# Four graph-attention blocks on eight cores: the third block's softmax scale moves ahead of the transposes

## What was changed

In the third block the probabilities are multiplied by their row's scale on GpSimd, four heads (128x512) at a time, before TensorE transposes them. The product with `v` then gives the scaled heads with the features in partitions, as the output projection takes them, and ScalarE and VectorE split them straight from that PSUM bank. `heads_copy`, `turn_heads`, `heads` and `transpose_out` are gone for `k` 4 to 7. The lists of steps of all engines are in a new order, in all blocks; the first block's heads work as before.

```diff
     def transpose_probs(k, g, b):
-        pe.wait_ge(core.probs_ready, 6 * k + 3 * g + b + 1)
+        if k < PAIRS:
+            pe.wait_ge(core.probs_ready, 6 * k + 3 * g + b + 1)
+        else:
+            pe.wait_ge(core.probs_scaled, 6 * (k - PAIRS) + 3 * g + b + 1)
...
     def heads_product(k, g):
-        banks.claim(bank, core.heads_ready, 2 * k + g + 1)
+        if k < PAIRS:
+            banks.claim(bank, core.heads_ready, 2 * k + g + 1)
+        else:
+            banks.claim(bank, core.oT_low_ready, 2 * (k - PAIRS) + g + 1)
...
-    def transpose_out(k, g):
-        n = 2 * (k - PAIRS) + g
-        pe.wait_ge(core.heads_ready, 2 * k + g + 1)
-        bank = bank_oT(k, g)
-        banks.claim(bank, core.oT_low_ready, n + 1)
-        for c in range(CH):
-            mm = pe.transpose(ps[:, bank, c * P:(c + 1) * P], core.heads_out[:, g, c * P:(c + 1) * P], ident[:, :])
-        mm.then_inc(core.oT_done, 1)
...
     def exponentials(k, g, b):
         if k > 1 and b == 0:
-            act.wait_ge(core.heads_ready, 2 * (k - 2) + g + 1)
+            if k < PAIRS + 2:
+                act.wait_ge(core.heads_ready, 2 * (k - 2) + g + 1)
+            else:
+                act.wait_ge(core.row_scale_ready, 2 * (k - 2 - PAIRS) + g + 1)
...
     def out_high(k, g):
-        act.wait_ge(core.oT_done, n + 1)
+        act.wait_ge(core.pv_done, 2 * k + g + 1)
-        act.activation(core.oT_high[:, :, :].rearrange("p c q -> p (c q)"), ps[:, bank_oT(k, g), 0:D],
+        act.activation(core.oT_high[:, :, :].rearrange("p c q -> p (c q)"), ps[:, bank_pv(k, g), 0:D],
                        ACT.Copy).then_inc(core.oT_high_ready, 1)
...
     def out_low(k, g):
-        dve.tensor_tensor(core.oT_low[:, :, :].rearrange(flat), ps[:, bank_oT(k, g), 0:D],
+        dve.tensor_tensor(core.oT_low[:, :, :].rearrange(flat), ps[:, bank_pv(k, g), 0:D],
...
+    def scale_probs(k, g, b):
+        n = 2 * (k - PAIRS) + g
+        pool.wait_ge(core.row_scale_ready, n + 1)
+        four = core.probs[:, g, 4 * b:4 * b + 4, :]
+        pool.tensor_tensor(four, four, spread(core.row_scale[:, g, 4 * b:4 * b + 4], [P, 4, P]), ALU.mult).then_inc(
+            core.probs_scaled, 1)
```

An extract of TensorE's list in the third block:

```diff
     transpose_probs(4, 0, 2)
-    project_k(5, 2)
-    transpose_probs(4, 1, 0)
+    project_q(5, 2)
     heads_product(4, 0)
-    project_q(5, 2)
-    turn_heads(4, 0)
     project_v(5, 0)
     head_scores(5, 0)
     project_v(5, 1)
-    transpose_out(4, 0)
+    transpose_probs(4, 1, 0)
+    transpose_x(6, 0)
     transpose_probs(4, 1, 1)
```

More of the change, by code:

```diff
@@ L1355, in scalar_program @@
     exponentials(1, 0, 2)
+    exponentials(1, 1, 0)
+    q_out(2, 0)
     exponential(0, 0, 0)
-    normalise(1)
-    q_out(2, 0)
-    q_out(2, 1)
     probs_out(1, 0, 0)
@@ L1362, in scalar_program @@
     probs_out(1, 0, 2)
+    q_out(2, 1)
+    normalise(1)
+    split_high(4)
+    heads_copy(1, 0)
+    probs_out(1, 1, 0)
     q_out(2, 2)
-    split_high(4)
+    exponentials(1, 1, 1)
     h_out(0, 0, 1)
-    heads_copy(1, 0)
-    exponentials(1, 1, 0)
-    exponentials(1, 1, 1)
+    split_high(5)
+    probs_out(1, 1, 1)
     x_high(3, 0)
-    probs_out(1, 1, 0)
-    probs_out(1, 1, 1)
     x_high(3, 1)
@@ L1384, in scalar_program @@
     exponentials(2, 1, 1)
+    exponentials(2, 1, 2)
+    normalise(2)
+    h_out(1, 0, 0)
+    probs_out(2, 0, 0)
     probs_out(2, 0, 1)
-    normalise(2)
     probs_out(2, 0, 2)
-    exponential(0, 0, 1)
-    h_out(1, 0, 0)
+    heads_copy(2, 0)
     probs_out(2, 1, 0)
+    normalise(3)
+    h_out(1, 0, 1)
     probs_out(2, 1, 1)
-    heads_copy(2, 0)
+    q_out(3, 2)
+    split_high(6)
+    split_high(7)
     exponential(1, 0, 0)
-    split_high(6)
-    normalise(3)
-    exponentials(2, 1, 2)
-    q_out(3, 2)
-    h_out(1, 0, 1)
     relu(0, 0)
-    split_high(7)
     h_out(0, 1, 0)
@@ L1462, in scalar_program @@
     h_out(3, 1, 1)
+    exponentials(4, 0, 0)
+    exponentials(4, 0, 1)
+    exponentials(4, 0, 2)
+    exponential(3, 1, 1)
     normalise(10)
-    exponential(3, 1, 1)
-    exponentials(4, 0, 0)
     normalise(11)
-    exponentials(4, 0, 1)
+    x_high(5, 0)
+    split_high(12)
+    x_high(5, 1)
     normalise(12)
-    x_high(5, 0)
-    exponentials(4, 0, 2)
-    x_high(5, 1)
-    split_high(12)
-    split_high(13)
+    exponentials(4, 1, 0)
+    exponentials(4, 1, 1)
     q_out(5, 0)
     q_out(5, 1)
-    exponentials(4, 1, 0)
+    exponentials(4, 1, 2)
     probs_out(4, 0, 0)
@@ L1479, in scalar_program @@
     probs_out(4, 0, 2)
-    heads_copy(4, 0)
-    split_high(14)
     normalise(13)
     q_out(5, 2)
+    out_high(4, 0)
+    split_high(13)
+    split_high(14)
+    exponentials(5, 0, 0)
     probs_out(4, 1, 0)
-    exponentials(4, 1, 1)
-    exponentials(4, 1, 2)
-    out_high(4, 0)
     probs_out(4, 1, 1)
+    x_high(6, 0)
     normalise(14)
-    x_high(6, 0)
+    probs_out(4, 1, 2)
     x_high(6, 1)
-    probs_out(4, 1, 2)
-    exponentials(5, 0, 0)
-    heads_copy(4, 1)
+    out_high(4, 1)
     exponentials(5, 0, 1)
     exponentials(5, 0, 2)
+    normalise(15)
     exponentials(5, 1, 0)
-    out_high(4, 1)
     q_out(6, 0)
     q_out(6, 1)
-    normalise(15)
+    exponentials(5, 1, 1)
+    exponentials(5, 1, 2)
     probs_out(5, 0, 0)
@@ L1505, in scalar_program @@
     normalise(16)
-    heads_copy(5, 0)
     q_out(6, 2)
+    out_high(5, 0)
+    normalise(17)
     probs_out(5, 1, 0)
-    exponentials(5, 1, 1)
-    exponentials(5, 1, 2)
-    normalise(17)
+    probs_out(5, 1, 1)
     h_high3(4, 0, 0)
-    probs_out(5, 1, 1)
+    h_high3(4, 0, 1)
     probs_out(5, 1, 2)
-    h_high3(4, 0, 1)
-    heads_copy(5, 1)
-    out_high(5, 0)
     x_high(7, 0)
+    out_high(5, 1)
+    x_high(7, 1)
     exponentials(6, 0, 0)
-    x_high(7, 1)
     exponentials(6, 0, 1)
+    exponentials(6, 0, 2)
+    exponentials(6, 1, 0)
     m_high(4, 0, 0)
-    exponentials(6, 0, 2)
+    exponentials(6, 1, 1)
     q_out(7, 0)
-    exponentials(6, 1, 0)
-    out_high(5, 1)
     q_out(7, 1)
-    exponentials(6, 1, 1)
     q_out(7, 2)
+    exponentials(6, 1, 2)
+    split_high(15)
+    split_high(16)
     normalise(18)
-    split_high(15)
-    exponentials(6, 1, 2)
     m_high(4, 0, 1)
@@ L1535, in scalar_program @@
     normalise(19)
+    linear_copy3(4, 0, 0)
+    exponential3(4, 0, 0)
+    linear_copy3(4, 0, 1)
     probs_out(6, 0, 0)
@@ L1648, in scalar_program @@
     delta_out(5, 1, 1)
+    linear_copy3(6, 1, 0)
+    normalise(24)
     relu(7, 0)
@@ L1750, in largest @@
         if k > PAIRS + 1:
-            chain.wait(("row_scale", k - 2, g))
+            dve.wait_ge(core.row_scale_ready, 2 * (k - 2 - PAIRS) + g + 1)
         chain.done(dve.tensor_reduce(core.abs_max[:, k % 2, g, :], core.scores[:, g, :, :], AX_X, ALU.max,
@@ L2067, in vector_program @@
     k_out(1, 0)
+    heads_inverse(0, 0)
+    heads(0, 0)
     k_out(1, 1)
     k_out(1, 2)
-    heads_inverse(0, 0)
-    heads(0, 0)
-    heads_inverse(0, 1)
     add_residual(0)
@@ L2076, in vector_program @@
     v_out(1, 0)
+    heads_inverse(0, 1)
+    heads(0, 1)
+    v_out(1, 1)
     x_low(2, 0)
     x_low(2, 1)
-    v_out(1, 1)
-    heads(0, 1)
-    add_residual(1)
-    y_stats(1)
     score_max(1, 0, 0)
     score_max(1, 0, 1)
-    y_aggregate(1)
     score_max(1, 0, 2)
     score_max(1, 0, 3)
+    add_residual(1)
+    split_low(3)
+    maxima(0, 0, 0)
     score_max(1, 1, 0)
     score_max(1, 1, 1)
-    maxima(0, 0, 0)
     exp_bias(0, 0, 0)
+    y_stats(1)
+    y_aggregate(1)
+    score_max(1, 1, 2)
     k_out(2, 0)
+    k_out(2, 1)
+    deltas(0, 0, 0)
+    score_max(1, 1, 3)
+    k_out(2, 2)
     heads_inverse(1, 0)
-    score_max(1, 1, 2)
-    k_out(2, 1)
-    k_out(2, 2)
-    score_max(1, 1, 3)
-    split_low(3)
     v_out(2, 0)
+    split_low(4)
     linear_out(0, 0, 0, 0)
-    deltas(0, 0, 0)
-    split_low(4)
+    heads(1, 0)
+    add_residual(2)
+    y_stats(2)
     x_low(3, 0)
-    heads(1, 0)
     x_low(3, 1)
-    add_residual(2)
-    denominator(0, 0, 0)
-    inverse_squared(0, 0, 0)
-    linear_out(0, 0, 0, 1)
     score_max(2, 0, 0)
@@ L2112, in vector_program @@
     score_max(2, 0, 2)
+    linear_out(0, 0, 0, 1)
     score_max(2, 0, 3)
-    y_stats(2)
-    heads_inverse(1, 1)
     score_max(2, 1, 0)
     score_max(2, 1, 1)
+    k_out(3, 0)
+    k_out(3, 1)
     score_max(2, 1, 2)
     score_max(2, 1, 3)
-    k_out(3, 0)
-    k_out(3, 1)
-    split_low(5)
-    v_out(2, 1)
-    heads(1, 1)
-    k_out(3, 2)
-    y_aggregate(2)
     maxima(0, 0, 1)
     exp_bias(0, 0, 1)
+    heads_inverse(2, 0)
+    k_out(3, 2)
+    split_low(5)
+    y_aggregate(2)
+    v_out(2, 1)
@@ L2129, in vector_program @@
+    heads_inverse(1, 1)
+    heads(1, 1)
+    masked_delta(0, 0, 0)
+    add_residual(3)
+    linear_out(0, 0, 0, 2)
+    y_stats(3)
     deltas(0, 0, 1)
-    masked_delta(0, 0, 0)
+    denominator(0, 0, 0)
+    inverse_squared(0, 0, 0)
     denominator(0, 0, 1)
-    linear_out(0, 0, 0, 2)
+    linear_out(0, 0, 1, 0)
     join(0, 0, 0)
-    linear_out(0, 0, 1, 0)
     linear_out(0, 0, 1, 1)
```

(330 more changed lines are left out.)

868 lines of the change are left out of this document (394 added, 474 removed).

## The computation

```python
x = _layernorm(x + L0(x, adj, ...))          # masked attention, 12 heads
x = _layernorm(x + L1(x, adj, ...))          # two graph layers
x = _layernorm(x + L2(x, adj, adj, ...))     # below
x = _layernorm(x + L3(x, adj, ...))          # two graph layers

def L2(x, spatial_encoding, edge_encoding, Wq, Wk, Wv, bv, Wo):
    q = (x @ Wq.T).reshape(b, n, 12, 32)
    k = (x @ Wk.T).reshape(b, n, 12, 32)
    v = (x @ Wv.T + bv).reshape(b, n, 12, 32)
    scores = einsum('bqhd,bkhd->bhqk', q, k) * scale + bias   # bias = 2 adj
    # a row whose scores are all zero gives zero
    p = nan_to_num(softmax(where(row_nonzero, scores, -inf)))
    out = einsum('bhqk,bkhd->bqhd', p, v).reshape(b, n, 384)
    return out @ Wo.T + bo
```

## The kernel as it stood

| what | value |
| --- | --- |
| time, median of 3 runs | 416.99 us (415.75 to 417.35) |
| the profiled execution's own time | 416.66 us |
| its span, slowest core | 414.9 us |
| spans of the 8 cores | 410.8 to 414.9 us |
| granted TensorE clock, mean by core | 0.979 to 0.990 of full |
| busy: TensorE, VectorE, ScalarE, GpSimd | 391.9, 310.5, 234.7, 185.6 us |

### Profiler output for the unedited kernel

The page is one execution under the profiler, slowest core; times in us unless marked ns, Lnnn a source line. Parts: engine busy times, 40 slices in busy tenths (PEclk is TensorE's granted clock), DMA queues, the critical chain, the costliest instruction groups (busy, mean ns, idle before and its releaser), DMA issues.

```text
span 414.9 us, 9601 instructions; the slowest of 8 cores (410.8 to 414.9 us)
## 1 busy us (share of the span) xinstructions
PE 391.9 (94%) x3218; PEld 360.2 (87%) x3218; DVE 310.5 (75%) x1173; ACT 234.7 (57%) x729; POOL 185.6 (45%) x311
## 2 busy tenths in 40 slices
PE   5899999999999999999999999999999999999870
PEld 4789899989998998999998989998999999999750
DVE  2262778568888987978998988778766764689886
ACT  3358698739724633322638888749784453353542
POOL 2122330535434475457736440140615371763986
PEclk8789999999999999999999999999999999999996
DMA  6996032100310000211010530010100000000112
GB/s 152 242 127 180 2 99 83 57 2 3 114 58 2 2 0 0 62 54 58 1 59 2 129 103 2 2 57 3 58 2 2 13 2 2 13 2 1 40 39 77
DMA packets 15216, 19.75 MB, mean 48 GB/s; under 512 B 1344, under 2 KB 15168, under 8 KB 15168
## 3 DMA queue, kind: packets, MB, share of 16 engines
q1 hardware_dynamic: 15168, 19.14, 17.1%
HBM read 17.57 MB, written 1.57 MB: 46 GB/s over the span
## 4 chain that ended last, share of the span: by engine, by line
PE 84%; DVE 3%; POOL 3%; DMA 3%; issue 2%; ACT 2%; SPq 1%; DVEq 0%; ACTq 0%; POOLq 0%
PE psum L103 20%; PE psum L105 18%; PE psum L104 18%; PE psum L571 5%; PE psum L668 5%; PE psum L563 3%; DMA v_bias<-in_L_gnn_bv_dram 3%; PE psum L582 3%; PE psum L638 3%; PE psum L630 2%; PE psum L725 2%; PE psum L591 1%; PE psum L515 1%; PE psum L600 1%; POOL y_rstd L2785 1%
## 5 line engine op out<-in xcount | busy, mean ns | idle before, releaser
L1198 ACT ACTIVATE probs<-scores,neg_max 128x128 f32<-128x128 f32 x192 | 74.4, 397 | 10.5 <-DVE neg_max L1743 10.5
L103 PE MATMUL psum<-high,hT_low 128*128 128x384 f32 x192 | 69.3, 361 | 0.0
L105 PE MATMUL psum<-high,hT_high 128*128 128x384 f32 x192 | 64.6, 336 | 0.0
L104 PE MATMUL psum<-low,hT_high 128*128 128x384 f32 x192 | 64.5, 336 | 0.0
L1743 DVE CUSTOM_DVE_ANT_0 scores<-psum,edge_bias 128x128 f32<-128x128 f32 x192 | 42.5, 285 | 10.3 <-issue 5.7
L103 PE MATMUL psum<-xT_high,low 128*128 128x256 f32 x144 | 44.4, 308 | 3.2 <-DVE low L1687 2.8
L104 PE MATMUL psum<-xT_low,high 128*128 128x256 f32 x144 | 41.7, 289 | 0.0
L2820 POOL TENSOR_TENSOR z<-z,gain 128x384 f32<-128x384 f32 x28 | 29.3, 1050 | 27.7 <-DVE z L1924 16.0
L105 PE MATMUL psum<-xT_high,high 128*128 128x256 f32 x144 | 41.6, 289 | 0.0
L103 PE MATMUL psum<-hT_high,low 128*128 128x256 f32 x144 | 41.5, 288 | 0.1
L104 PE MATMUL psum<-hT_low,high 128*128 128x256 f32 x144 | 40.1, 279 | 0.0
(11 more groups left out here) (162 smaller groups left out, 1113.3 us busy)
## 6 DMA issues: line engine op xcount, KB each, us to landing
out_dram<-x SPq DMA_DIRECT2D x8, 192.0 KB, 1.9
x<-in_x_dram SPq DMA_DIRECT2D x1, 1152.0 KB, 18.2
raw<-in_L_gnn_WlT_dram SPq DMA_DIRECT2D x2, 576.0 KB, 6.5
raw<-in_L_gnn_WsT_dram SPq DMA_DIRECT2D x2, 576.0 KB, 6.2
raw<-in_L_gnn_WrT_dram SPq DMA_DIRECT2D x2, 576.0 KB, 4.5
raw<-in_L_gnn_W_leftT_dram SPq DMA_DIRECT2D x2, 576.0 KB, 5.4
raw<-in_L_gnn_W_rightT_dram SPq DMA_DIRECT2D x2, 576.0 KB, 3.9
raw<-in_L_gnn_W_linT_dram SPq DMA_DIRECT2D x2, 576.0 KB, 6.1
```

The costliest lines, as they stand in the source:

```text
L103: pe.matmul(out, sl, mh, start=(i == 0), stop=False)
L104: pe.matmul(out, sh, ml, start=False, stop=False)
L105: last = pe.matmul(out, sh, mh, start=False, stop=(i == n - 1))
L1198: ins = act.activation(core.probs[:, g, pos, :], core.scores[:, g, pos, :], ACT.Exp, scale=-1.0, bias=core.neg_max[:, g, pos:pos + 1], acc ...
```

## Forecast, written ahead of the run

The prediction took TensorE to bound the kernel where the change acts. It summed 417.0 - 5.5 (transposes) + 1 (new gaps) - 1 (new order), about 411.5 us, and predicted 411.4 us, range 407.5 to 415.0.

## Measured

Faster: a run takes 0.8% less time than it did.

| what | before | changed |
| --- | --- | --- |
| time, median of 6 runs each, same chip | 416.56 us (415.75 to 417.58) | 412.81 us (411.72 to 413.94) |
| ratio to before | | 0.992, interval 0.9899 to 0.994 |
| the profiled execution's own time | 416.66 us | 411.72 us |
| spans of the 8 cores | 410.8 to 414.9 us | 404.3 to 410.0 us |
| busy: TensorE, VectorE, ScalarE, GpSimd | 391.9, 310.5, 234.7, 185.6 us | 386.5, 308.0, 232.5, 211.6 us |

The account below looks back on a forecast made before the run.

Parts of the forecast that it names:

- 5.5 us saved, from the transposes' share of the chain of waits: Third block: removing head-product turns and scaled-head transposes saves 2.9 and 2.6 us of the 220 to 335 us chain.
- The handoffs, eight ScalarE copies and eight VectorE products as slack: Third block: these and a round of handoffs between heads product and output projection lie beside a full TensorE, counted as slack.
- At most 1 us of new gaps from GpSimd: Third block: GpSimd products stand between exponentials and transposes; TensorE has other work meanwhile, so at most 1 us of gaps.
- 1.35 us for each GpSimd product, 32 us in all: Third block: 24 GpSimd products of 128x512 at 1.35 us each, some 32 us over about 110 us.
- 1 us won back by the new order, late in the fourth block: Late fourth block: the new order may win about 1 us back from the gaps there.
- The rival: GpSimd's in-order 32 us make TensorE wait 1 us per graph, 8 against 5.5 saved: about 419.5 us; slower: chance 0.07.

## Review

### Why the prediction came near, point by point

The main cause of the gain is TensorE's own time. In the kernel before it has almost no gap where the change acts (0.5 us idle from 200 to 370 us), and the change takes 48 transposes of 128x128 from it. With these put back into the changed kernel, ahead of each heads product and waiting for nothing, the time was 414.45 us against 415.15 of before (ratio 0.9985, 0.9963 to 1.0008), where the changed kernel, on a chip where the clock held, takes 410.41 us against 414.76 (ratio 0.988, 0.9829 to 0.9931). So with the transposes in place everything else in the change together is worth within half a per cent of nothing. Without them the new order is worth something too: taken out of the old order, together with their handoffs and without any scaling, they give 3.3 us (411.86 against 415.15), and the new order the rest.

Besides the times, a stretch is compared below: from the first head scores of pair 1, some 40 us from the start, to the end of TensorE's last product, median of the eight cores. It was 356.9 us before. The new order has 1.1 us more work in it, one projection; where an old and a new order are compared, that is taken off.

- **5.5 us saved, from the transposes' share of the chain of waits.** The mechanism was right, the size a fifth too large: put back into the changed kernel, they lengthen the stretch by 4.5 us (358.0 against 353.5 us). They are 5.4 us of the chain, but only 5.0 us of TensorE's busy time, and without them TensorE waits 0.5 us longer elsewhere, for steps of ScalarE that they had covered. Taken out alone in the old order they gave only 2.8 us on the stretch (354.1 against 356.9 us) and 3.3 us of the time: busy time fell by 4.8 us and idle time rose by 1.9.
- **The handoffs, eight ScalarE copies and eight VectorE products as slack.** They held in the sum: with the path short and TensorE's transposes back, the stretch at equal work is 356.9 us, as before, and 0.7 us of the time is left, no more than the runs can resolve. GpSimd's step, which costs 0.9 us, is in it, so the shorter path and the new order may be worth about as much together; the path was not tried by itself.
- **At most 1 us of new gaps from GpSimd.** The size held: without the scaling the stretch was 352.6 us, with it 353.5. The way was another. The prediction looked for transposes that wait for their scaling; one 0.5 us wait of a product was added instead, for VectorE. At 210.1 us a VectorE `tensor_scalar` on `z` (0.47 us without the scaling) took 1.33 us, to 211.43; GpSimd's first product started at 210.18 and, at 1.05 us, ended about 211.2. VectorE's row maxima came 0.8 us later, and TensorE, which needed their banks, waited. The Trainium skill's page "SBUF — State Buffer", section "Who interferes with whom", says that a VectorE `tensor_scalar` in a 2-port mode and a GpSimd instruction exclude each other for a whole instruction, through ports that they share, and that whoever issues first gets them. The trace fits the first half, as far as it goes: one instruction held up the other, by 0.86 us; in which mode VectorE ran is not recorded. It does not fit the second: by the recorded starts VectorE was 0.08 us ahead, and still it was the one that waited.
- **1.35 us for each GpSimd product, 32 us in all.** Too much: 1.05 us each, 24.8 us. The time of a 128x384 sum was scaled by size; the product with a broadcast column, 613 ns at 128x256, was the better model (twice that is 1.23).
- **1 us won back by the new order, late in the fourth block.** This step failed as it was put. From 335 us on TensorE's waits are 2.6 us before and 3.2 us in the new order without the scaling. What the order wins lies earlier and needs the removal: without the transposes and without scaling, the old order took 411.86 us and the new one 409.94, 1.9 us less, with overlapping intervals, and the stretch at equal work is 2.6 us shorter; the waits from 200 to 350 us fall from 2.2 to 0.7 us. With the transposes put back, the new order and the rest came to nothing on the stretch. So the 1 us lost to gaps and the 1 us won by the order, which cancel in the sum, did so by luck: measured on the stretch, the removal alone brought 2.8 us, the order won 2.6 and GpSimd's step cost 0.9, together 4.5. A new first stretch on ScalarE, part of the order too, gave nothing: 409.83 us with the old one, 410.41 with the new.
- **Left out of the sum: the clock.** In the first measurement the four cores of one die were granted a mean of 0.88 to 0.89 from 260 to 280 us and took 1.5 to 2.7 us longer over the stretch; in each of the six runs the median of their mean clocks was below that of the other die. Why it fell on that die was not tried. The gain was 3.75 us there and 4.35 us on a chip where the clock held, but that the clock makes this difference is not shown: the kernel before took 416.56 us there and 414.76 on the other, and the intervals of the two ratios overlap.

The forecast of 411.4 us is 5.6 us below the 416.99 known then; both measured savings, 3.75 and 4.35 us, are smaller. What is missing is the transposes' price, 4.5 us instead of 5.5, and on the first chip a loss to the clock that nobody had counted.

The rival, in which GpSimd's work makes TensorE wait 1 us for each of eight graphs, did not come about: GpSimd sat idle 21.2 us waiting for the row scales, and TensorE waited for its products only once, 0.2 us.

### What to carry to other kernels

Where an engine has no gaps, price work taken from it by its length in the chain of waits, and expect less. Here a fifth was missing in an order made for the removal and half in the old order: the work was also cover for waits of others, and a new order is what wins that part back. Work moved to an engine with idle time can be cheap even in the middle of a path: 24.8 us on GpSimd cost 0.9 us here. Look then for the instructions of VectorE that will run beside it. When the metric is the slowest of eight cores, compare a stretch that starts after the loads: in the changed kernel at full clock it agreed to 0.7 us between the eight cores, where their spans differed by 3.5. A forecast made from one session's time does not carry over to another chip; count from the kernel before as timed beside it.

### What the runs showed of the hardware

- A VectorE `tensor_scalar` of 128x384 took 0.47 us alone and 1.33 us where GpSimd began a 128x512 product 0.08 us after it. In the kernel before, the longest of that line took 1.17 us.
- GpSimd's `tensor_tensor` with one input a broadcast column took 613 ns for 128x256 and 1041 ns (median; mean 1049) for 128x512; with both inputs full it took 1008 ns for 128x384 before and a mean of 1186 ns in the changed kernel.
- The granted clock of all four cores of one die fell to a mean of 0.88 to 0.89 over 20 us while TensorE was busy without a gap, on one chip; the same kernel on a second chip and its variants on a third kept 1.00; products of 128x256 then started at 0.13 us from one another, against 0.12 us at full clock.
- Transposes of 128x128 cost 0.11 us each in a row of three, though each is recorded with 272 ns: the next one starts before the record of the last ends, and the chain of waits shows the spacing. 48 of them added 5.0 us to TensorE's busy time.
